# Query columns regrouped by group, head and token, tiles that begin at their group, and one 8 by 32 set of edge keys

## The chip, the cores and the metric

One Trainium2 chip, all 8 cores, one program. Four cores share each of the two batches; a core owns every fourth token of its batch (256 of 1024). Nothing is exchanged between cores. The metric is the device time in microseconds of the slowest core, as the median of several runs. Less is better.

## The reference, cut to what matters

```python
x = x + layernorm(attention(layernorm(x)))      # x: (2, 1024, 128) float32
x = x + layernorm(moe_ffn(layernorm(x)))        # 8 experts, top 2, plus a shared expert
# attention: 16 heads of 64, ONE key/value vector per token for all heads (k = v = x @ Wkv),
# one "null" key in front that every query sees: 1025 keys
sim  = q @ kv.T                                  # q scaled by 64 ** -0.5
attn = softmax(where(j > i + 1, -max, sim))      # key j is the token j - 1: causal, own token included
out  = (attn @ kv) @ Wout
```

## The kernel before, in words

Keys are laid in 8 tiles of 128 columns (`KB = 8`). Column 0 is the null key, so column 128·kb is the last key of the 128 tokens ahead of it. A core's 256 tokens are 8 groups of 32 (`GQ = 32`); group g owns the tokens whose diagonal lies in tile g. Heads are worked on in 4 quads of 4 heads (`QH = 4`), so a quad has 256 x 4 = 1024 query columns.

The order of the query columns in `q_split` and `q_hi` is token, then head (`queries_of`, L336: "p (t r a)", the inner index of one head pair's half is 4 floats away from the next token of the same head). The matmuls of `queries` (L728) leave the queries of two heads on 2 x 64 partitions of a PSUM bank; `high_queries` (L522, ScalarE, written at L527) copies each half to the rounded high part, `low_queries` (L1123, VectorE, written at L1128) takes the rest, PSUM minus high part, into partitions 64 to 127. For the first quad these are L527 with L1245 and L597. `copy_queries` (L530, L533) copies the high part once more.

The last key of a tile's predecessor belongs to the last token of its group as well. So each tile kb begins two tokens ahead of its group (`first_of = 32 kb - 2`), with a mask of 136 columns, and the key column 1024, which no tile holds, is a "fix" of one key by four query columns (L828 to L832, L634, L852 to L857, L462 to L467, L884 to L887).

A step is the scores of one or more tiles in two PSUM banks (1024 columns). Quads 1 and 2 have 6 steps each, tiles [0], [4, 7], [6, 5], [3], [2], [1]; quads 0 and 3 are cut in two blocks of 128 tokens, 6 steps too. Of a step TensorE does (`score`, L774) a matmul with the high keys (L799) and one with the low keys (L802) for every piece of a tile that lies in one bank, and a mask (L805). ScalarE takes the exponential (L614) into `psums` (tile 0) or `probs`; GpSimd adds `probs` to `psums` for the denominators (`add_up`, L380, L391; VectorE in the last block), and TensorE multiplies with the values (`weigh`, L835, L849). 

Between these, in an order written out by hand in `FILL` and `FIRST_FILL`, TensorE makes the row maxima of the next quad in 14 units ("max": L753 and the mask L756; VectorE reduces each at L1137), turns the maxima ("mt", L764; VectorE spreads them at L1159), makes the denominators of the quad before ("den", L770) and the queries of the quad after the next ("q", L735). All of these share three PSUM banks in turn (`take`, L713). VectorE has in its own queue, in that order, the maxima, the spreading, `normalize` of the quad before (two transposes L1167 and L1172, a reciprocal L1169, and the product `heads_out`, L1182), and `low_queries`. In quad 1 the means of L1196 and L1197 stand ahead of the maxima, and a cast at L1279 ahead of the first `normalize`; after quad 2's fill come L1200 and L1301, then `normalize` of quad 2, whose result the projection (L892) waits for.

GpSimd has besides `add_up` the low parts of the experts' weights, chunk by chunk (`low_experts`, L437, L439), placed after steps by `LOW_ON_POOL` and behind the loop over the steps. The keys of `HIGH_AT` and `DOWN_AT` place ScalarE's side of the weights by step number.

After the steps: the projection and its norm, the logits, then the up and down matmuls of the experts (L1034 to L1064), some 33 us that the change doesn't touch.

Of the kernel before, what the change touches and what calls it, by code (L numbers as in the profile page):

```python
# [7 lines left out]
F32 = mybir.dt.float32  # L8
F32R = mybir.dt.float32r
BF16 = mybir.dt.bfloat16  # L10
ALU = mybir.AluOpType
# [4 lines left out]
P = 128  # L16
CH = 512
EPS = 1e-5
MASKED = -1.0e38
# [21 lines left out]
def wide_parts(p, dh, experts, tiles, heads, group):  # L41

    def spans(sizes):
        ends = np.cumsum(sizes)
        return [(int(e) - n, int(e)) for e, n in zip(ends, sizes)]

    return spans([p, 2 * dh, experts, 1, tiles]), spans([p, heads * (group + 2), p + 2, heads])
# [12 lines left out]
def sandwich_layer(nc, x_own, x_keys, wq, wide_f, wide_b, wout, w_up, sw2, w2, select, out):  # L62
# [40 lines left out]
    steps = []  # L103
    for q in range(QUADS):
        if 0 < q < QUADS - 1:
            steps += [(q, [(kb, first_of[kb], TOK) for kb in tiles]) for tiles in ORDER]
        else:
            steps += [(q, [(kb, max(first_of[kb], t * P), (t + 1) * P) for kb, t in parts]) for parts in BLOCKED]
    S, SPQ = len(steps), len(ORDER)
    NPB = 3  # L110

    LQ = SPQ * (QUADS - 1)
    BLOCK_STEPS = sum(parts[0][1] == 0 for parts in BLOCKED)
# [8 lines left out]
    def has_fix(s):  # L122

        return any(kb == KB - 1 for kb, _, _ in steps[s][1])
# [3 lines left out]
    sums_after, step_no, slot_step, adds = {}, {}, [], 0  # L128
    for s in range(S):
# [4 lines left out]
        sums_after[s] = adds  # L134

# [19 lines left out]
    FILL = {0: ["max"] * 3, 1: ["max"] * 4, 2: ["max"] * 4, 3: ["max"] * 3, 4: ["mt", "den"], 5: ["q"]}  # L155
# [40 lines left out]
    with ExitStack() as ctx:  # L196
# [18 lines left out]
        identb, maskt, maskn, maskf = (wideb_sb[:, a:b] for a, b in parts_b)  # L215
# [13 lines left out]
        psums = sb("psums", [P, 2, 2, HALF])  # L229

        wq_raw = psums[:].rearrange("p q r n -> p (q r n)")[:, 0:HEADS * DH]
# [40 lines left out]
        silu_sb, hidden = sb("silu_sb", [P, 3, TOK]), probs[:].rearrange("p s r (c n) -> p (s r c) n", n=TOK)  # L272
# [26 lines left out]
        scores_ready, probs_ready, fix_ready = sem("scores_ready"), sem("probs_ready"), sem("fix_ready")  # L299
# [17 lines left out]
        KV_BANKS, V_BANKS = (scores[:, 1, 1, :], o_ps[:]), (o_ps[:], scores[0:1, 1, 1, 0:DH])  # L317
# [35 lines left out]
        HIGH_AT = {1: (0, 1), 3: (2,), 4: (3,), 7: (4,), 9: (5,), 13: (6,), 15: (7,)}  # L353
# [15 lines left out]
        DOWN_AT = {LQ - 5: (0,), LQ - 3: (1,), LQ - 1: (2, 3)}  # L369
# [10 lines left out]
        def add_up(eng, s):  # L380

            q, parts = steps[s]
            eng.wait_ge(probs_ready, s + 1)

            eng.wait_ge(av_done, (s if parts[0][0] == 0 else SPQ * q) + 1)
            off, n = 0, sums_after[s] - len(others(s))
            for kb, t0, t1 in others(s):
                w = QH // 2 * (t1 - t0)
                eng.wait_ge(summed, n) if n else None
                acc = psums[:, q % 2, :, QH // 2 * t0:QH // 2 * t1]  # L390
                eng.tensor_tensor(acc, acc, probs[:, step_no[s] % NPB, :, off:off + w], ALU.add).then_inc(summed, 1)  # L391
# [34 lines left out]
        def _(pool):  # L426
# [30 lines left out]
            for s in range(LQ):  # L457
                q = s // SPQ
                if others(s):
                    add_up(pool, s)  # L460
                if s % SPQ == SPQ - 1:

                    pool.wait_ge(summed, sums_after[s])
                    pool.wait_ge(fix_ready, q + 1)
                    last = psums[0:1, q % 2, :, HALF - QH // 2:HALF]
# [981 lines left out]
```

## Time and profile before

| | us |
|---|---|
| three runs | 145.71, 146.91, 161.42 |
| median | 146.91 |
| the profiled execution, its own time | 147.24 |
| its span, slowest core (core 2) | 145.4 |
| spans of the eight cores | 139.3 to 145.4 |
| busy in the span: TensorE / weight loads / VectorE / ScalarE / GpSimd | 130.3 / 88.8 / 99.4 / 84.4 / 79.7 |
| around the span (147.24 - 145.4) | 1.8 |

The engine times are of one profiled execution, on its slowest core. In the rows, PE is TensorE, PEld its weight load, DVE VectorE, ACT ScalarE, POOL GpSimd. "[1.43 <-DVE q_split L1128]" is the engine's idle time ahead of the row and what ended it. A matmul of 32-bit floats (L849, L770) shows as two instructions. Ends of matmuls are modelled, their starts are not.

### The profile page before, as it was taken

The numbers are of one execution on the slowest core, as the hardware profiler recorded it, in microseconds if no ns is written. First come the engines' busy times: TensorE is split into PE (matmuls) and PEld (weight loads), VectorE is DVE, ScalarE is ACT, GpSimd is POOL, SyncE is SP. The second block draws the span as 40 slices with busy tenths as digits, with TensorE's granted clock in tenths as the row PEclk, the third lists the DMA queues.
The fourth block names the chain that finished last, engine by engine and source line by source line (L and its number), as shares of the span: only waits on it lengthen the run. The fifth ranks groups of instructions, "written<-read, shape, count | busy, mean of one in ns | idle before, by whom it ended". The sixth has DMA issues, their size and how long they took to land.

```text
span 145.4 us, 2389 instructions; the slowest of 8 cores (139.3 to 145.4 us)
## 1 busy us (share of the span) xinstructions
PE 130.3 (90%) x826; PEld 88.8 (61%) x826; DVE 99.4 (68%) x221; ACT 84.4 (58%) x170; POOL 79.7 (55%) x82
## 2 busy tenths in 40 slices
PE   7629999997999989999599999879969999999980
PEld 2117535574657657545266546567839978999970
DVE  6555444368667797779536699977476746799942
ACT  4056869078651964429737462507267768796672
POOL 6032360029399979697057584905960099565910
PEclk9975865599999999999789999999999999999999
DMA  3899993003400330000000000000000000000001
GB/s 80 201 233 257 312 271 109 5 0 93 121 0 0 113 89 17 0 0 0 5 2 0 0 0 5 0 0 0 0 2 5 0 0 5 0 2 0 0 0 36
DMA packets 6429, 7.12 MB, mean 49 GB/s; under 512 B 362, under 2 KB 5546, under 8 KB 6418
## 3 DMA queue, kind: packets, MB, share of 16 engines
q1 hardware_dynamic: 6418, 6.99, 17.8%
q8 instruction: 6, 0.10, 0.3%
q14 instruction: 5, 0.04, 0.1%
HBM read 6.85 MB, written 0.13 MB: 48 GB/s over the span
## 4 chain that ended last, share of the span: by engine, by line
PE 65%; DVE 19%; ACT 7%; DMA 4%; issue 2%; SPq 1%; DVEq 0%
PE scores L1049 12%; PE misc L753 11%; PE o_ps L849 7%; PE o_ps L1062 5%; PE scores L799 5%; DMA wide_sb<-wide_f 4%; PE scores L802 4%; DVE heads_out L1182 3%; ACT q_split L527 3%; DVE q_split L1128 3%; PE scores L901 2%; PE misc L1082 2%; PE misc L756 2%; PE misc L849 2%; DVE den_t L1167 1%
## 5 line engine op out<-in xcount | busy, mean ns | idle before, releaser
L391 POOL TENSOR_TENSOR psums<-psums,probs 128x392 f32<-128x392 f32 (+8 forms) x29 | 31.3, 1079 | 16.5 <-issue 7.2
L1137 DVE TENSOR_REDUCE m_part<-misc 128x1 f32<-128x258 f32 (+5 forms) x56 | 26.0, 497 | 18.4 <-PE misc L756 9.5
L614 ACT ACTIVATE probs<-scores 128x904 f32<-128x904 f32 (+8 forms) x22 | 15.9, 722 | 23.5 <-PE scores L802 14.4
L495 POOL TENSOR_TENSOR probs<-probs,comb_wide 128x256 f32<-128x256 f32 x22 | 17.9, 841 | 12.9 <-ACT comb_wide L696 8.7
L753 PE MATMUL misc<-keys_both,q_split 128*128 128x384 f32 (+10 forms) x56 | 20.4, 420 | 3.8 <-DVE q_split L1128 3.3
L799 PE MATMUL scores<-q_split,keys_both 128*128 128x512 f32 (+6 forms) x54 | 20.4, 398 | 0.0
L753 PEld LDWEIGHTS misc<-keys_both,q_split 128*128 128x128 f32 (+1 forms) x56 | 10.7, 209 | 12.6 <-issue 4.8
L802 PE MATMUL scores<-q_hi,keys_both 128*128 128x512 f32 (+6 forms) x54 | 18.2, 352 | 0.0
L439 POOL TENSOR_TENSOR wu_lo<-wu_raw,wu_hi 128x752 fp32r<-128x752 f32 x8 | 14.3, 1788 | 6.3 <-ACT wu_hi L538 6.3
L1349 DVE TENSOR_TENSOR q_split<-probs,q_hi 128x256 fp32r<-128x256 f32 (+1 forms) x24 | 14.1, 609 | 3.0 <-ACT q_hi L684 2.9
L849 PE MATMUL o_ps<-probs,v_sb 128*64 128x196 f32 (+8 forms) x116 | 13.7, 347 | 0.0
L799 PEld LDWEIGHTS scores<-q_split,keys_both 128*128 128x128 f32 x54 | 10.5, 204 | 2.8 <-issue 2.7
L802 PEld LDWEIGHTS scores<-q_hi,keys_both 128*128 128x128 f32 x54 | 10.8, 199 | 0.6
L1343 DVE TENSOR_TENSOR probs<-silu_sb,scores 128x256 f32<-128x256 f32 (+1 forms) x23 | 9.2, 410 | 2.2 <-ACT silu_sb L673 2.2
L684 ACT ACTIVATE q_hi<-probs 128x256 fp32r<-128x256 f32 (+1 forms) x24 | 9.4, 412 | 1.6 <-POOL probs L495 1.5
L1049 PE MATMUL scores<-xo_hi,wu_hi 128*128 128x256 f32 (+1 forms) x46 | 9.8, 294 | 0.0
L673 ACT ACTIVATE silu_sb<-scores 128x256 f32<-128x256 f32 (+1 forms) x23 | 8.5, 378 | 1.7 <-PE scores L1049 1.4
L527 ACT ACTIVATE q_split<-misc 64x512 fp32r<-64x512 f32 x6 | 6.6, 1094 | 4.9 <-PE misc L735 4.9
L1049 PE MATMUL scores<-xo_lo,wu_hi 128*128 128x256 f32 (+1 forms) x46 | 9.3, 284 | 0.0
L1049 PE MATMUL scores<-xo_hi,wu_lo 128*128 128x256 f32 (+1 forms) x46 | 9.2, 282 | 0.0
L849 PEld LDWEIGHTS o_ps<-probs,v_sb 128*64 128x64 f32 x116 | 6.5, 136 | 4.4 <-issue 3.0
L614 ACT ACTIVATE psums<-scores 128x512 f32<-128x512 f32 (+1 forms) x6 | 4.4, 740 | 7.5 <-PE scores L805 5.0
(193 smaller groups left out, 279.3 us busy)
## 6 DMA issues: line engine op xcount, KB each, us to landing
wu_raw<-w_up SPq DMA_DIRECT2D x8, 376.0 KB, 5.7
wout_sb<-wout SPq DMA_DIRECT2D x1, 512.0 KB, 10.9
psums<-wq SPq DMA_DIRECT2D x1, 384.0 KB, 6.7
heads_out<-select SPq DMA_DIRECT2D x1, 280.0 KB
xk_sb<-x_keys SPq DMA_DIRECT2D x2, 128.0 KB, 3.0
xk_sb<-x_keys SPq DMA_DIRECT2D x1, 256.0 KB, 4.6
wide_sb<-wide_f SPq DMA_DIRECT2D x1, 136.5 KB, 5.8
psums<-wq SPq DMA_DIRECT2D x1, 128.0 KB, 5.5
```

The lines of the kernel that those rows point to most:

```text
L391: eng.tensor_tensor(acc, acc, probs[:, step_no[s] % NPB, :, off:off + w], ALU.add).then_inc(summed, 1)
L439: pool.tensor_tensor(wu_lo[:, :, chunk(c)], wu_raw[:, c % NRAW, :, :], wu_hi[:, :, chunk(c)].bitcast(F32), ALU.subtract).then_inc(up_low, 1)
L495: pool.tensor_tensor(hidden[0:rows, i % NH, :], hidden[0:rows, i % NH, :], comb_wide[0:rows, gate, :], ALU.mult).then_inc(scaled, 1)
L527: act.activation(queries_of(q_split, q, odd)[0:DH], bank[odd * DH:(odd + 1) * DH, :, :], ACT.Copy).then_inc(q_high, 1)
L614: return act.activation(dst.rearrange("p r (t a) -> p r t a", a=QH // 2), src, ACT.Exp)
L753: mm = pe.matmul(bank[:, 0:n], q_split[rows, q % 2, g * P:(g + 1) * P], k_hi[rows, c0:c0 + n], start=True, stop=True)
L799: pe.matmul(dst, k_hi[:, kb * P:(kb + 1) * P], q_split[:, par, cols], start=True, stop=False)
L802: mm = pe.matmul(dst, k_lo[:, kb * P:(kb + 1) * P], q_hi[:, par, cols], start=False, stop=True)
L849: mm = pe.matmul(bank[odd * DH:(odd + 1) * DH, dst], v_sb[:, kb, :], src, start=kb == 0, stop=False, skip_group_check=True)
L1049: mm = pe.matmul(up_bank(i)[0:rows, m, :], weights[:, m, c0:c0 + rows], tokens[:], start=m == 0 and weights is wu_hi and tokens is xo_hi, ...
L1137: dve.tensor_reduce(m_part[:, g, slot:slot + 1], misc[:, use_no["max", q, i] % MB, 0:n], AX_X, ALU.max).then_inc(unit_max, 1)
L1349: dve.tensor_tensor(hidden_lo[0:rows, i % NHS, :], hidden[0:rows, i % NH, :], hidden_hi[0:rows, i % NHS, :].bitcast(F32), ALU.subtract).th ...
```

## The change

The query columns of a quad run by group, head, token: 32 tokens of one head lie side by side. Each tile begins exactly at its group. The eight keys at columns 128, 256, ..., 1024 form one set: 8 keys by the 32 columns that are the last token of each group in each head, with a mask that keeps only the block diagonal. It comes at the end of a quad's last step (in the last quad in two halves). Two tiles now share a step where their columns make exactly or nearly 1024, so quads 1 and 2 have five steps, and there are 22 steps in place of 24. `probs` and `psums` lie in the same column order as the scores, and the parity of the heads is picked where TensorE reads them.

```diff
-    first_of = [max(0, GQ * kb - 2) for kb in range(KB)]
-    ORDER = [[0], [4, 7], [6, 5], [3], [2], [1]]
-    BLOCKED = [[(0, 0), (1, 0)], [(2, 0), (3, 0), (4, 0)], [(0, 1), (1, 1)], [(2, 1), (3, 1)], [(4, 1), (5, 1)],
-               [(6, 1), (7, 1)]]
+    ORDER = [[0], [1, 7], [2, 6], [3, 5], [4]]
+    BLOCKED = [[(0, 0), (1, 0), (3, 0)], [(2, 0)], [(0, 1), (1, 1)], [(2, 1), (3, 1)], [(4, 1), (6, 1)],
+               [(5, 1), (7, 1)]]
...
+    def edge_groups(s):
+        q = steps[s][0]
+        if s == start[q + 1] - 1:
+            return (KB // 2, KB) if q == QUADS - 1 else (0, KB)
+        return (0, KB // 2) if s == LQ + BLOCK_STEPS - 1 else None
...
-    FILL = {0: ["max"] * 3, 1: ["max"] * 4, 2: ["max"] * 4, 3: ["max"] * 3, 4: ["mt", "den"], 5: ["q"]}
+    FILL = {0: ["max"] * 4, 1: ["max"] * 5, 2: ["max"] * 5, 3: ["mt", "den"], 4: ["q"]}
...
-        v_sb, v_fix = sb("v_sb", [P, KB, DH]), sb("v_fix", [1, DH])
+        v_sb, v_edge = sb("v_sb", [P, KB, DH]), sb("v_edge", [KB, DH])
-        probs = sb("probs", [P, NPB, 2, HALF])
-        probs_fix = sb("probs_fix", [1, 2, QH])
+        probs = sb("probs", [P, NPB, COLS])
+        probs_edge = sb("probs_edge", [KB, 2, KB * QH])
...
-            return part[:, q % 2, :].rearrange("p (t r a) -> p r a t", r=2, a=QH // 2)[:, odd]
+            return part[:, q % 2, :].rearrange("p (g r a n) -> p r a g n", g=KB, r=2, n=GQ)[:, odd]
+        def parity_of(part, odd):
+            return part.rearrange("p (g r n) -> p g r n", r=2, n=GQ * QH // 2)[:, :, odd]
...
-        HIGH_AT = {1: (0, 1), 3: (2,), 4: (3,), 7: (4,), 9: (5,), 13: (6,), 15: (7,)}
+        HIGH_AT = {1: (0, 1), 3: (2,), 4: (3,), 7: (4,), 9: (5,), 12: (6,), 14: (7,)}
-        DOWN_AT = {LQ - 5: (0,), LQ - 3: (1,), LQ - 1: (2, 3)}
+        DOWN_AT = {LQ - 4: (0,), LQ - 2: (1,), LQ - 1: (2, 3)}
...
-                    last = psums[0:1, q % 2, :, HALF - QH // 2:HALF]
-                    pool.tensor_tensor(last, last, probs_fix[:, q % 2, :].rearrange("p (r a) -> p r a", r=2), ALU.add
-                                       ).then_inc(sums_ready, 1)
+                    ends = psums[0:KB, q % 2, GQ - 1::GQ]
+                    pool.tensor_tensor(ends, ends, probs_edge[:, q % 2, :], ALU.add).then_inc(sums_ready, 1)
...
-                    done = exponential(psums[:, q % 2, :, QH // 2 * t0:QH // 2 * t1], 0, first)
+                    done = act.activation(psums[:, q % 2, QH * t0:QH * t1], step_cols(s)[:, 0:first], ACT.Exp)
...
-                    mm = pe.matmul(bank[h * DH:(h + 1) * DH, :], key_scale[:], psums[:, q % 2, h, :], start=True,
-                                   stop=True, skip_group_check=True)
+                    mm = pe.matmul(bank[odd * DH:(odd + 1) * DH, :], key_scale[:], parity_of(psums[:, q % 2, :], odd),
+                                   start=True, stop=True, skip_group_check=True)
...
-                if has_fix(s):
-                    dst, last = step_cols(s)[0:1, at:at + QH], slice(COLS - QH, COLS)
-                    pe.matmul(dst, k_hi[:, N:N + 1], q_split[:, par, last], start=True, stop=False)
-                    pe.matmul(dst, k_lo[:, N:N + 1], q_hi[:, par, last], start=False, stop=True)
-                    mm = pe.matmul(dst, identb[0:1, 0:1], maskf[0:1, :], start=False, stop=True, skip_group_check=True)
+                if edge_groups(s):
+                    e0, e1 = (QH * g for g in edge_groups(s))
+                    dst, last = step_cols(s)[0:KB, at:at + e1 - e0], slice(GQ * e0 + GQ - 1, GQ * e1, GQ)
+                    pe.matmul(dst, k_hi[:, P:N + 1:P], q_split[:, par, last], start=True, stop=False)
+                    pe.matmul(dst, k_lo[:, P:N + 1:P], q_hi[:, par, last], start=False, stop=True)
+                    mm = pe.matmul(dst, identb[0:KB, 0:KB], maske[0:KB, e0:e1], start=False, stop=True,
+                                   skip_group_check=True)
...
-                        src = (probs[:, step_no[s] % NPB, odd, off:off + w] if kb else psums[:, q % 2, odd, dst])
+                    src = probs[:, step_no[s] % NPB, off:off + w] if kb else psums[:, q % 2, QH * t0:QH * t1]
...
+                    g0, g1 = edge_groups(s)
                     for odd in range(2):
-                        mm = pe.matmul(bank[odd * DH:(odd + 1) * DH, HALF - QH // 2:HALF], v_fix[:],
-                                       probs_fix[:, q % 2, odd * QH // 2:(odd + 1) * QH // 2], start=False,
-                                       stop=False, skip_group_check=True)
+                        mm = pe.matmul(bank[odd * DH:(odd + 1) * DH, P // 2 * g0 + GQ - 1:P // 2 * g1:GQ], v_edge[:],
+                                       edge_of(q, g0, g1, odd), start=False, stop=False, skip_group_check=True)
...
-                dve.tensor_tensor(heads_out[:, pairs, tokens], source.rearrange("p (t a) -> p a t", a=QH // 2),
-                                  inv[:, cols].rearrange("p (t a) -> p a t", a=QH // 2), ALU.mult).then_inc(o_done, 1)
+                heads, scale = [part.rearrange("p (g a n) -> p a g n", a=QH // 2, n=GQ) for part in (source, inv[:, cols])]
+                dve.tensor_tensor(heads_out[:, pairs, tokens].rearrange("p a (g n) -> p a g n", n=GQ), heads, scale,
+                                  ALU.mult).then_inc(o_done, 1)
...
-        mask_t = np.where(seen[:P, None] > per * (np.repeat(np.arange(GQ + 2), QH) - 2)[None, :] + c, MASKED, 0)
+        query = per * np.tile(np.arange(GQ), QH) + c
+        mask_t = np.where(seen[:P, None] > query[None, :], MASKED, 0)
+        mask_e = np.where((tile[-1] <= per * (GQ - 1) + c) & (np.repeat(np.eye(KB), QH, axis=1) > 0), 0, MASKED)
```

The denominators of the last quad get the edge in the same two halves (`denominators_of_edge`, four small matmul instructions each in place of L884 to L887 once), the masks of a tile are 128 columns in place of 136, and the steps that gate `take`, `spread_rows` and `add_up` are found from lists in place of multiples of six.

## Rows read from the trace of the kernel before

**Rows 1.** Spans and granted TensorE clock of all cores

```profile
core 2: 145.4 us, clock 0.930
core 3: 139.3 us, clock 0.976
```

**Rows 2.** Busy time by stretch, core 2 (stretch, then PE, PEld, DVE, ACT, POOL, clock)

```profile
20.00:30.00 10.00, 10.00 (x37) 5.49 (x37) 4.06 (x9) 6.08 (x11) 0.60 (x2) 0.52 0.31 93
...
82.95:95.31 12.36, 11.23 (x75) 5.99 (x74) 11.63 (x14) 6.10 (x10) 8.69 (x9) 1.00 0.01 1
68.96:70.56 1.60, 0.00 (x1) 0.01 (x1) 1.51 (x2) 1.60 (x4) 0.00 (x0) 1.00 0.00 0
70.56:74.00 3.44, 3.44 (x10) 1.41 (x11) 0.72 (x2) 1.14 (x2) 0.34 (x1) 0.51 0.02 5
```

**Rows 3.** Who waited for whom: us in total, times, longest

```profile
PE misc L753 <- DVE q_split L1128: 3.3, 3, 1.6
PE misc L892 <- DVE heads_out L1182: 1.1, 1, 1.1
```

**Rows 4.** Groups by line and shape: count, busy us, mean ns

```profile
L527 ACT ACTIVATE q_split<-misc 64x512 fp32r<-64x512 f32 x6 | 6.6, 1094 | 4.9 <-PE misc L735 4.9
...
L1128 DVE TENSOR_TENSOR q_split<-misc,q_split 64x512 fp32r<-64x512 f32 x6 | 6.5, 1082 | 1.0 <-ACT q_split L527 0.7
...
L614 ACT ACTIVATE psums<-scores 128x1024 f32<-128x1024 f32 x2 | 2.0, 1024 | 0.1
...
L1121 DVE TENSOR_TENSOR early<-scores,early 128x512 fp32r<-128x512 f32 x2 | 1.4, 692 | 0.7 <-ACT early L520 0.7
...
L584 ACT ACTIVATE keys_both<-scores 128x512 fp32r<-128x512 f32 x1 | 0.6, 604 | 1.0 <-PE scores L916 1.0
```

**Rows 5.** Pieces of the scores in quad 1 (start us, duration us)

```profile
49.84 0.25 PE L799 MATMUL scores<-q_split,keys_both 128*128 128x8 f32 x1
...
50.06 0.31 PE L799 MATMUL scores<-q_split,keys_both 128*128 128x136 f32 x1
...
56.53 0.48 PE L799 MATMUL scores<-q_split,keys_both 128*128 128x512 f32 x1
...
57.12 0.31 PE L799 MATMUL scores<-q_split,keys_both 128*128 128x136 f32 x1
```

**Rows 6.** Order of time around the queries of quad 1

```profile
33.30 2.23 ACT L527 ACTIVATE q_split<-misc 64x512 fp32r<-64x512 f32 x2 [0.90 <-PE misc L735]
...
33.63 0.69 DVE L1159 TENSOR_TENSOR q_hi<-misc,wide_sb 8x512 fp32r<-8x512 f32 x1 [0.48 <-PE misc L764]
...
34.44 2.21 DVE L1128 TENSOR_TENSOR q_split<-misc,q_split 64x512 fp32r<-64x512 f32 x2
...
36.71 0.33 PE L753 MATMUL misc<-keys_both,q_split 128*128 128x130 f32 x1 [1.43 <-DVE q_split L1128]
```

**Rows 7.** The same around the queries of quad 2

```profile
48.68 2.21 DVE L1128 TENSOR_TENSOR q_split<-misc,q_split 64x512 fp32r<-64x512 f32 x2 [0.73 <-ACT q_split L527]
...
50.95 0.33 PE L753 MATMUL misc<-keys_both,q_split 128*128 128x130 f32 x1 [0.27 <-DVE q_split L1128]
...
54.10 1.76 DVE L1137 TENSOR_REDUCE m_part<-misc 128x1 f32<-128x130 f32 x5
54.45 0.52 PEld L753 LDWEIGHTS misc<-keys_both,q_split 128*128 128x128 f32 x2 [0.58 <-DVE m_part L1137]
54.45 0.71 PE L753 MATMUL misc<-keys_both,q_split 128*128 128x256 f32 x2 [0.43 <-DVE m_part L1137]
```

**Rows 8.** Order of time from quad 1's turned maxima to quad 2's first values

```profile
62.64 0.39 PE L764 MATMUL misc<-wide_sb,m_all 128*8 128x128 f32 x2
...
67.57 0.71 DVE L1182 TENSOR_TENSOR heads_out<-o_sb,inv 128x512 f32<-128x512 f32 x1
...
68.32 2.18 DVE L1128 TENSOR_TENSOR q_split<-misc,q_split 64x512 fp32r<-64x512 f32 x2
...
70.56 0.47 PE L753 MATMUL misc<-keys_both,q_split 128*128 128x130 f32 x1 [1.60 <-DVE q_split L1128]
```

**Rows 9.** GpSimd and VectorE after quad 2's turned maxima

```profile
86.41 1.79 POOL L439 TENSOR_TENSOR wu_lo<-wu_raw,wu_hi 128x752 fp32r<-128x752 f32 x1
86.48 2.28 DVE L1182 TENSOR_TENSOR heads_out<-o_sb,inv 128x512 f32<-128x512 f32 x1
...
93.02 2.15 DVE L1182 TENSOR_TENSOR heads_out<-o_sb,inv 128x512 f32<-128x512 f32 x1
```

More of the change, by code:

```diff
@@ L120, in others, with first_tile_of @@
         return [part for part in steps[s][1] if part[0]]
-    def has_fix(s):
-        return any(kb == KB - 1 for kb, _, _ in steps[s][1])
+    def first_tile_of(s):
+        q, end = steps[s][0], steps[s][1][0][2]
+        return next(i for i in range(start[q], start[q + 1]) if steps[i][1][0][0] == 0 and steps[i][1][0][2] == end)
+    def edge_groups(s):
[3 more added lines that the diff above has]
+        return (0, KB // 2) if s == LQ + BLOCK_STEPS - 1 else None
     sums_after, step_no, slot_step, adds = {}, {}, [], 0
+    edges_after, edges = {}, 0
     for s in range(S):
@@ L791, in score @@
-                    end, col = at + QH * (t1 - t0), QH * t0
+                    end, col, masked = at + QH * (t1 - t0), QH * t0, t0 == GQ * kb
                     while at < end:
                         n = min(end, (at // CH + 1) * CH) - at
-                        made.append((kb, step_cols(s)[:, at:at + n], slice(col, col + n), mask, min(masked, n)))
-                        at, col, masked = at + n, col + n, 0
-                def high(kb, dst, cols, mask, masked):
-                    pe.matmul(dst, k_hi[:, kb * P:(kb + 1) * P], q_split[:, par, cols], start=True, stop=False)
@@ L801, in low, with high @@
-                def low(kb, dst, cols, mask, masked):
+                        made.append((kb, step_cols(s)[:, at:at + n], slice(col, col + n), masked, at % CH == 0))
+                        at, col, masked = at + n, col + n, False
+                def high(kb, dst, cols, masked, first):
+                    pe.matmul(dst, k_hi[:, kb * P:(kb + 1) * P], q_split[:, par, cols], start=first, stop=False,
+                              skip_group_check=True)
+                def low(kb, dst, cols, masked, first):
@@ L837, in weigh @@
                 pe.wait_ge(probs_ready, s + 1)
-                if s % SPQ == 0 and q:
+                if place[s] == 0 and q:
                     pe.wait_ge(o_copied, q)
@@ L975, in _ @@
             for s, (q, _) in enumerate(steps):
-                pos = s % SPQ
-                if pos == SPQ - 1:
+                pos, last = place[s], s == start[q + 1] - 1
+                if last:
                     make(q, pos, slice(None))
@@ L981, in _ @@
                     score(s + 1)
-                if pos < SPQ - 1:
+                if not last:
                     make(q, pos, slice(0, 2))
@@ L985, in _ @@
                     weigh(s)
-                if pos < SPQ - 1:
+                if not last:
                     make(q, pos, slice(2, None))
@@ L1263, in _ @@
                     find_mean(x_mean[:], x_sb[:])
-                for pos in range(SPQ):
+                for pos in range(start[q + 1] - start[q]):
                     for kind, of, i in fill_of(q).get(pos, []):
```

159 lines of the change are left out of this document (82 added, 77 removed).

## The prediction

> **What bounds the kernel now.** I read the cores first, then the stretches, the waits, and the order of time at each place where a wait stands. The eight cores do the same work in 139.3 to 145.4 us, and the longest has one of the lower granted clocks, 0.930 [rows 1]: the slowest core is one whose TensorE spent longer at 1.2 GHz. From 20 to 30 us TensorE is shown busy throughout at 0.52 of the clock [rows 2]. So between the change's first instruction (near 16 us) and the projection, TensorE's own queue sets the time, except where it stands still. There the waits view names two things that end on the path: TensorE waits three times, 3.3 us in all, for the low part of the queries, and once, 1.1 us, for `heads_out` [rows 3]. From 82.95 to 95.31 VectorE is busy 11.63 of 12.36 us [rows 2], an unbroken chain from the turned maxima of quad 2 to that `heads_out`. The reader is to see three sorts of time: matmul issue, two queue-long waits on VectorE, and clock.
>
> **The copies of the queries.** A copy of 64x512 into `q_split` takes 1094 ns on ScalarE and 1082 ns on VectorE. The same number of columns out of PSUM, rounded the same way but written side by side, takes 604 ns (L584) and 692 ns (L1121). The exponential, which in the old order reads and writes pieces of two floats, takes 1024 ns for 1024 columns, the full rate [rows 4]. So what doubles the copy is single floats 16 bytes apart, not rearrangement as such; in the new order 32 floats lie side by side. I take 0.60 and 0.69 us. Ends: no gain (1.09 and 1.08), or these. The distance to the contiguous rows is nil in shape but for the partitions (64 for 128), so I take that end.
>
> The Trainium skill explains it ("Advanced Engine Details and Errata", "Memory Cachelines"): accesses that move to a new 16-byte line each time pay, two or more in a line don't. With the trace this agrees, 1094 against 604 ns. The same section says that PSUM has lines of two floats and that matmuls slow down significantly on any non-contiguous PSUM pattern. That speaks against the change: the edge matmuls write every 32nd column. No row here shows such a write.
>
> For these edge writes my own bounds: four instructions of 16 columns in `weigh` per quad, where four of 2 columns stood. Even at one column per 10 ns, far beyond the 0.22 us for a pair of 8 columns [rows 5], it is 4 x 0.16 = 0.6 us per quad, 2.6 us in all; at the price of the fix's matmuls it is nothing. I take nothing, and keep the 2.6 us for the range: 145.2 at that end.
>
> **First transition, quad 0 to 1.** ScalarE copies from 33.30, VectorE's two low parts start at 34.44 behind the spreading (33.63 + 0.69 = 34.32), and TensorE starts at 36.71 after 1.43 us idle [rows 6]. New: ScalarE's first ends at 33.9, so VectorE starts at 34.35 and ends at 34.35 + 2 x 0.69 = 35.75; 36.71 - 35.8 = **0.9 us**. TensorE still waits 0.5 us then.
>
> **Second transition, and quad 1 to its maxima.** The low parts end at 50.89, and TensorE idles 0.27 us; with the means behind them VectorE reaches its maxima at 54.10, and TensorE stands 0.43 us for a bank [rows 7]. New: ScalarE saves 0.5 and VectorE 0.4 on its second, so the low parts end near 49.7 and the first wait goes. The means begin 1.2 us earlier and end near 52.9. But `FILL` now wants a fourth maximum right after the first `weigh`, before the next score, near 52.5: some 0.6 us of wait against 0.43. Together 0.27 + 0.43 - 0.6 = 0.1 us.
>
> Then the scores. In a middle quad 14 pairs (high, low) become 12 and 4664 columns 4608; the masks stay 8, the three matmuls of the fix become three of 32 columns. A pair of 8 columns costs 50.06 - 49.84 = 0.22 us; one of 512 behind a mask costs 57.12 - 56.53 = 0.59, against 2 x 512 / 2.4 GHz = 0.43 [rows 5]: a step's start or a mask leaves some 0.1 that is not columns. Two pairs less is 0.44, 56 columns twice 0.05, one start less 0.1: 0.6 us per middle quad. The values need the same 16 products; their columns fall by 1%. Quad 1: 0.1 + 0.6 = **0.7 us**. In quad 0 one pair goes (13 to 12): **0.2 us**.
>
> **Quad 1 from the turned maxima.** From 62.64 VectorE works without a pause (spreading, cast, `normalize`, low parts) until 68.32 + 2.18 = 70.50, and TensorE, whose work of that stretch ends at 68.96, starts at 70.56 [rows 2, 8]. VectorE loses 2 x 0.39 = **0.8 us** of it. TensorE's own work shrinks by about 0.3, so the wait is 1.1 us in place of 1.6. Next bound is the same chain, so nothing of TensorE's shortening counts here.
>
> **Quad 2 to its maxima.** Same fill and scores, no means: **0.6 us**.
>
> **From there to `heads_out`.** TensorE gains nothing by itself: VectorE's chain of 12.36 us decides [rows 2]. In it two products take 2.28 and 2.15 us, where the one at 67.57 took 0.71; the first starts 0.07 us behind a GpSimd instruction of 1.79 us and ends 0.56 us behind its end (88.76 against 88.20) [rows 8, 9]. VectorE waited for GpSimd, then worked. So 1.57 + 1.44 = 3.0 us of the chain are collisions. In the new order the turned maxima come ahead of the quad's last but one `weigh`, and what GpSimd has left then is the sum of [3, 5], of [4] and the edge: it starts the next chunk about 2.5 us after the maxima turned, against 86.41 - 82.95 = 3.5. The first product starts 3.5 us after, so it meets the last 0.8 of the chunk in place of all of it: 1.0 saved. The second depends on details; I leave it. TensorE's floor for this stretch is 11.2 busy, less one step's boundary, plus the edge's extra half (some 0.4): about 11. So at most 1.4 can be had, and if the first is met in full, 0. Or one collision more, wout's centring (L1200) or the means, -1.5. I take **1.1 us**.
>
> The Trainium skill has this as a lock ("SBUF — State Buffer", "Who interferes with whom"): the VectorE instruction with two SBUF inputs and the GpSimd instruction hold a shared pair of ports for a whole instruction, and whoever is first wins. The 0.56 us above agree. By it a VectorE instruction can also hold up GpSimd's sums, by as long as its own 0.7 us; that is one way into rival (a), at the price given there.
>
> **The end.** The last step has 512 columns in place of 400, the one before 768 in place of 904; the exponential of the last grows by 112 columns (0.1 us), the values and denominators by 56 columns in four instructions each (0.2), VectorE's last sum shrinks by 136 columns (0.14), and one start and 24 columns come off the scores. The edge's sum in GpSimd replaces one of 1x4 and has slack. **0 us**, within 0.3. The loads and weight copies of ScalarE and GpSimd keep their place within the quads, one step earlier by number, and SP's queue waits only on GpSimd's chunks; nothing is moved past it.
>
> **Sum.** 0.9 + 0.2 + 0.7 + 0.8 + 0.6 + 1.1 = 4.3 us. Against the profiled execution's own time, 147.24 (span 145.4 and 1.8 around it), 142.9; that execution stood 0.3 above the median of the runs, so 142.6.
>
> **Rivals.**
> *(a) The gain stops at VectorE.* Everything that TensorE saves in quads 1 and 2 runs into VectorE's queue: the fourth maximum waits longer, the chain behind quad 2's maxima keeps both collisions or takes one more. For it: 11.63 of 12.36 us busy. Against: the stretches in front are full of TensorE. It loses 1.1 and 1.5 more: 142.6 + 2.6 = 145.2 us.
> *(b) Slower: TensorE's clock.* After the wait of 1.6 us the clock fell to 0.51 for 3.44 us, at a cost of 3.44 x 0.49 = 1.7 us [rows 2], and the 20 to 30 us stretch ran at 0.52, 4.8 us lost. The new first step holds three tiles, the maxima stand in runs of five, and waits lie elsewhere; if the slowest core keeps 1.2 GHz until 40 us in place of 30, it loses 5 us: 142.6 + 5 = 147.6. It decides from 4.3 us lost, 8.8 us more at the low clock. Against: the first transition's wait shrinks.
> *(c) The fall at 70 us doesn't come,* as the wait before it is 1.1 in place of 1.6: 142.6 - 1.7 = 140.9. Against: the slowest of eight is picked, and other cores fall elsewhere.
> *(d) The copies aren't faster* (the cost is the 64 partitions, or the type): 0.9, 0.3 and 0.8 go, 144.6.
>
> **How the numbers follow.** Forecast 0.57 (its own range 141.2 to 144.3), (a) 0.15, (b) 0.07, (c) 0.13, (d) 0.08. The measurement tells about 2% from no change, so below 144.0 is faster and above 149.8 slower: of the forecast 0.50, all of (c), and a little of (a) and (d), 0.67; slower needs 14 us more at the low clock or a further mechanism, 0.05; 0.28 between. The range takes in (c) down to 140.0 and (a), up to 146.8, and leaves out (b).
>
> **What would show it.** L527 near 600 ns and L1128 near 690; TensorE's wait for `q_split` under 1.8 us in place of 3.3; 24 score pairs in the two middle quads in place of 28; the turned maxima of quad 1 about 1.8 us earlier (at 60.8) on a core of like clock; from the turned maxima of quad 2 to the projection 11.3 us in place of 12.4, with one `heads_out` product under 1.6 us. Wrong it is if the copies keep 1.1 us, if a wait on `m_part` exceeds 1.5 us, if edge matmuls show 100 ns or more apiece between starts, or if the slowest core's clock is below 0.91.

## The result, and the profile after

| | before | after |
|---|---|---|
| median, 20 runs each on the same chip | 147.58 us | 145.36 us |
| ratio, 95% interval | | 0.9898 [0.9862, 0.9934] |
| profiled execution, its own time | 147.24 us | 146.37 us |
| span of the slowest core | 145.4 (core 2) | 144.6 (core 5) |

By the ratio the kernel became 1.0% faster, some 1.5 us (the medians are 2.2 apart), where 4.3 were forecast. (In the profiled execution after, cores 0 to 3 took 1.9 us more in the median than cores 4 to 7; what is said of a wait below holds for cores of both groups.)

The first view is the groups by line and shape, after, with busy us and mean ns. These lines answer to [rows 4].

```profile
L547 ACT ACTIVATE q_split<-misc 64x512 fp32r<-64x512 f32 x6 | 3.6, 593 | 5.9 <-PE misc L751 5.8
...
L1153 DVE TENSOR_TENSOR q_split<-misc,q_split 64x512 fp32r<-64x512 f32 x6 | 4.1, 690 | 0.4 <-ACT q_split L547 0.2
...
L961 PE MATMUL scores<-q_split,minus_ident 64*128 64x512 f32 x2 | 0.7, 447 | 0.0
```

The copies cost what was forecast (0.60 and 0.69 us). The waits view, after, answers to [rows 3]:

```profile
PE misc L769 <- DVE q_split L1153: 2.9, 2, 2.3
PE misc L769 <- DVE m_part L1162: 2.2, 1, 2.2
```

The wait for `heads_out` is gone. The first transition, in the order of time, answers to [rows 6]: 0.65 us of idle time in place of 1.43.

```profile
31.08 0.33 PE L769 MATMUL misc<-keys_both,q_split 128*128 128x130 f32 x1 [0.65 <-DVE q_split L1153]
```

But there now stands a wait of 2.2 us for a maximum, and the longest wait for the queries has grown from 1.6 to 2.3 us. Both stand where an instruction of VectorE lies beside one of GpSimd and takes longer than elsewhere; I call this a meeting. The order of time, core 5, leads to the first of them (start, duration, idle before):

```profile
44.35 1.79 POOL L460 TENSOR_TENSOR wu_lo<-wu_raw,wu_hi 128x752 fp32r<-128x752 f32 x1
...
45.13 1.04 DVE L1223 TENSOR_SCALAR w_mean<-w_mean 128x8 f32<-128x8 f32 x1
...
46.62 2.60 POOL L412 TENSOR_TENSOR psums<-psums,probs 128x896 f32<-128x896 f32 x2 [0.47 <-ACT probs L644]
46.66 2.05 DVE L1223 TENSOR_SCALAR x_mean<-x_mean 128x2 f32<-128x2 f32 x1
...
48.74 1.09 DVE L1162 TENSOR_REDUCE m_part<-misc 128x1 f32<-128x130 f32 x3
49.09 0.29 PEld L769 LDWEIGHTS misc<-keys_both,q_split 128*128 128x128 f32 x1 [2.31 <-DVE m_part L1162]
49.09 0.58 PE L769 MATMUL misc<-keys_both,q_split 128*128 128x256 f32 x1 [2.18 <-DVE m_part L1162]
```

Two instructions of VectorE that scale 8 and 2 columns take 1.04 and 2.05 us, and each ends where an instruction of GpSimd ends (45.13 + 1.04 = 46.17 against 44.35 + 1.79 = 46.14; 48.71 against 48.69, the end of the first of the two sums that began at 46.62). In the kernel before they took 0.17 and 1.23 us: the second stood beside a shorter sum, of 520 columns, there. The maxima stand behind them in VectorE's queue, and `FILL` has TensorE want the fourth one before its next score. The second place is quad 1's end:

```profile
62.49 0.26 POOL L487 TENSOR_TENSOR psums<-psums,probs_edge 8x32 f32<-8x32 f32 x1
62.53 2.93 DVE L1305 CAST sel<-heads_out 40x1792 fp32r<-40x1792 f32 x1
62.71 1.79 POOL L460 TENSOR_TENSOR wu_lo<-wu_raw,wu_hi 128x752 fp32r<-128x752 f32 x1
...
68.00 1.41 DVE L1153 TENSOR_TENSOR q_split<-misc,q_split 64x512 fp32r<-64x512 f32 x2
...
69.46 0.48 PE L769 MATMUL misc<-keys_both,q_split 128*128 128x130 f32 x1 [2.27 <-DVE q_split L1153]
```

The cast took 1.37 us in the kernel before, 2.93 here beside GpSimd's chunk, and everything up to the low parts of the queries is 1.56 us later for it. It begins 0.04 us behind GpSimd's edge sum (L487), an instruction of 0.26 us that the change made larger (8x32, where the fix was 1x4), the chunk follows the edge sum without a gap, and the cast ends some 0.95 us behind the chunk. So it is on seven of the eight cores. On core 7 the cast began 0.33 us ahead of the edge sum:

```profile
59.85 1.20 DVE L1305 CAST sel<-heads_out 40x1792 fp32r<-40x1792 f32 x1
60.18 0.99 POOL L487 TENSOR_TENSOR psums<-psums,probs_edge 8x32 f32<-8x32 f32 x1
```

Here the edge sum took 0.99 us, the cast 1.20, and TensorE waited 0.54 us for the queries. This second meeting turns on a few tenths of a microsecond. The stretches, core 5 (columns as in [rows 2]), show what stood behind both waits, and two that went well:

```profile
20.00:30.00 10.00, 9.96 (x67) 6.57 (x67) 6.95 (x15) 7.62 (x15) 3.46 (x4) 1.00 0.27 75
49.09:55.00 5.91, 5.91 (x23) 3.63 (x23) 2.06 (x5) 1.96 (x2) 2.15 (x3) 0.50 0.01 3
69.46:75.00 5.54, 5.54 (x17) 2.99 (x18) 1.61 (x4) 0.46 (x1) 2.34 (x2) 0.50 0.01 3
83.10:94.63 11.53, 11.53 (x86) 6.71 (x86) 8.28 (x14) 5.19 (x12) 7.53 (x8) 1.00 0.01 1
```

After each wait TensorE ran at 1.2 GHz, on core 5 for all of these 5.9 and 5.5 us: some 2.9 and 2.8 us lost by clock, more than the waits themselves (on six of the eight cores the first fall was shorter and cost some 1.5 us). From 20 to 30 us core 5 runs at full clock, and so do all eight cores, where five of eight stood at 0.52 to 0.68 before [rows 2].

The starts of four TensorE instructions (first maxima, turned maxima of quads 1 and 2, projection) cut the span into parts; core 3 of before and core 7 of after are their kernels' fastest. The column "full clock" takes each part of before from a core whose clock didn't fall in it (cores 7, 6 and 3). Experiment 3, below, has both edits that take the meetings away; experiment 9 only shifts GpSimd's chunks.

| part, us | before, core 2 | before, core 3 | before, full clock | after, core 5 | after, core 7 | experiment 3, core 1 | experiment 9, core 4 |
|---|---|---|---|---|---|---|---|
| until the first maxima | 16.9 | 15.1 | | 16.8 | 15.6 | 16.8 | 16.9 |
| to quad 1's turned maxima | 45.7 | 41.5 | 41.4 | 44.0 | 42.5 | 38.6 | 38.6 |
| to quad 2's turned maxima | 20.3 | 20.3 | 18.8 | 22.3 | 17.6 | 17.2 | 18.0 |
| to the projection | 12.4 | 12.3 | 12.3 | 11.5 | 11.5 | 12.4 | 11.5 |
| to the end | 50.1 | 50.1 | 50.1 | 50.0 | 50.0 | 50.0 | 50.0 |

Each kernel's two cores differ by falls of the clock, so the slowest core mixes them. At full clock the three middle parts are 72.5 us before, 68.2 in experiment 3 and 68.1 in experiment 9: without the meetings and without falls of the clock the change is worth some 4.4 us (with what the edits themselves give). Up to quad 1's turned maxima core 7 of after is 1.0 us longer than core 3 of before: 3.9 us over experiment 3, of which the wait is 2.2 and the mean clock of 0.83 over ten microseconds 1.7.

### The profile page after: what moved, and what is told of

Same layout as the page of the kernel before. It is cut to its first block, busy times and chain, and to the rows that moved or that the text cites. A ratio compares the mean times of both kernels' runs of the same rounds, so it can differ in the third digit from the quotient of the medians.

```text
span 144.6 us, 2359 instructions; the slowest of 8 cores (137.2 to 144.6 us)
## 1 busy us (share of the span) xinstructions
PE 126.6 (88%) x815; PEld 88.0 (61%) x815; DVE 96.1 (66%) x221; ACT 79.6 (55%) x169; POOL 78.1 (54%) x80
## 4 chain that ended last, share of the span: by engine, by line
PE 59%; DVE 14%; POOL 7%; issue 6%; DMA 5%; ACT 5%; SPq 1%; POOLq 1%; DVEq 0%
PE misc L769 10%; PE o_ps L869 9%; POOL probs L515 7%; PE scores L813 6%; PE scores L1074 6%; DMA wide_sb<-wide_f 5%; PE scores L817 5%; DVE q_split L1153 3%; PE misc L869 2%; DVE sel L1305 2%; DVE m_part L1162 2%; PE misc L772 2%; PE scores L926 2%; PE misc L1107 1%; PE scores L936 1%
## 5 line engine op out<-in xcount | busy, mean ns | idle before, releaser
L412 POOL TENSOR_TENSOR psums<-psums,probs 128x512 f32<-128x512 f32 (+6 forms) x27 | 29.9, 1106 | 23.1 <-issue 11.6
L644 ACT ACTIVATE probs<-scores 128x512 f32<-128x512 f32 (+3 forms) x20 | 15.3, 768 | 27.4 <-PE scores L820 21.5
L515 POOL TENSOR_TENSOR probs<-probs,comb_wide 128x256 f32<-128x256 f32 x22 | 17.9, 837 | 12.9 <-ACT comb_wide L712 8.7
L769 PEld LDWEIGHTS misc<-keys_both,q_split 128*128 128x128 f32 (+1 forms) x56 | 11.7, 221 | 11.5 <-issue 3.6
L813 PE MATMUL scores<-q_split,keys_both 128*128 128x512 f32 (+3 forms) x48 | 18.3, 409 | 0.0
L817 PE MATMUL scores<-q_hi,keys_both 128*128 128x512 f32 (+3 forms) x48 | 16.9, 379 | 0.0
L869 PE MATMUL o_ps<-probs,v_sb 128*64 128x256 f32 (+6 forms) x108 | 13.9, 373 | 0.0
L869 PEld LDWEIGHTS o_ps<-probs,v_sb 128*64 128x64 f32 x108 | 7.1, 142 | 6.8 <-issue 5.2
L813 PEld LDWEIGHTS scores<-q_split,keys_both 128*128 128x128 f32 x48 | 9.7, 211 | 1.2 <-issue 0.5
L817 PEld LDWEIGHTS scores<-q_hi,keys_both 128*128 128x128 f32 x48 | 10.0, 209 | 0.6 <-issue 0.2
```

Source lines behind the costliest of these rows:

```text
L412: eng.tensor_tensor(acc, acc, probs[:, step_no[s] % NPB, off:off + w], ALU.add).then_inc(summed, 1)
L515: pool.tensor_tensor(hidden[0:rows, i % NH, :], hidden[0:rows, i % NH, :], comb_wide[0:rows, gate, :], ALU.mult).then_inc(scaled, 1)
L644: done = act.activation(probs[:, step_no[s] % NPB, 0:total(parts) - first], step_cols(s)[:, first:total(parts)], ACT.Exp)
L769: mm = pe.matmul(bank[:, 0:n], q_split[rows, q % 2, g * P:(g + 1) * P], k_hi[rows, c0:c0 + n], start=True, stop=True)
L813: pe.matmul(dst, k_hi[:, kb * P:(kb + 1) * P], q_split[:, par, cols], start=first, stop=False, skip_group_check=True)
L817: mm = pe.matmul(dst, k_lo[:, kb * P:(kb + 1) * P], q_hi[:, par, cols], start=False, stop=True, skip_group_check=True)
```

## The experiments

Each is timed against the kernel before on one chip; the ratio has its 95% interval. Theory A: the missing gain is in the two meetings of VectorE with GpSimd. Its rivals: B, the clock falls anyway and the waits aren't what costs; C, VectorE's chain behind quad 2 takes back what is won; or it is VectorE's work as such, or the shorter steps. D: most of the price of a long wait is the clock behind it. E: the early fall (near 20 us) came from the 0.27 us of idle time ahead of the first maxima; F: it came from matmuls that read the old order slowly.

**1. The means of `wout` and `x` behind the loop over the steps** (kernel after, `a_means`).

```diff
-                if q == 1:
-                    find_mean(w_mean[:], wout_sb[:])
-                    find_mean(x_mean[:], x_sb[:])
...
+            find_mean(w_mean[:], wout_sb[:])
+            find_mean(x_mean[:], x_sb[:])
             without_mean(wout_sb[:], wout_sb[:], w_mean[:], PAIRS).then_inc(wout_centered, 1)
```

> The changed kernel with the means of wout and x taken out of the head of quad 1 and put behind the loop over the quads, ahead of their use. Theory A (two new meetings of VectorE and GpSimd instructions in quad 1 hold TensorE for 2.2 and 2.3 us, where 0.6 and 1.1 were forecast): TensorE's 2.2 us wait for a maximum in quad 1 goes (0.3 or less stays), and the time falls by 1.5 to 2.5 us, ratio to the kernel before about 0.977. Rival B (the clock falls come anyway, the wait is not what costs): the wait goes and the time falls by under 0.7 us, ratio 0.985 to 0.990. Rival C (VectorE's chain behind quad 2 takes it back, as the means cost 2.0 us there): the wait for heads_out returns with over 1 us and the ratio is about 0.987.

137.70 us, ratio 0.9357 [0.9305, 0.941]. The waits view no longer has the wait for a maximum, and the one for the queries fell as well: the cast now begins 0.7 us ahead of the edge sum, no longer lies beside a chunk and takes 1.6 us:

```profile
PE misc L769 <- DVE q_split L1153: 1.6, 2, 0.9
```

One edit undid both meetings, and the clock was 1.00 on all cores from 25 to 95 us. The gain is far over the 2.2 us of the wait, and over what was expected (0.977). A part of C came: TensorE waits 0.8 us for `heads_out`.

**2. The cast of `sel` on ScalarE, behind step 7** (kernel after, `a_sel`).

```diff
-                                dve.tensor_copy(sel[:].rearrange("e g n -> e (g n)"), sel_raw).then_inc(sel_ready, 1)
...
+                if s == 7:
+                    act.wait_ge(sel_loaded, 16)
+                    act.activation(sel[:].rearrange("e g n -> e (g n)"), sel_raw, ACT.Copy).then_inc(sel_ready, 1)
```

> The changed kernel with the cast of the selection matrix on ScalarE behind step 7 in place of VectorE's queue after quad 1's maxima. Theory A: VectorE's chain from quad 1's turned maxima to the low queries shortens by the cast's 2.9 us; TensorE's wait of 2.3 us for the queries of quad 3 goes, and the fall of the clock behind it at 70 us on the slower cores; time down by 2 to 3 us, ratio about 0.975. Rival B: down by under 0.7 us.

139.91 us, 0.9515 [0.9475, 0.9556]. The waits and two stretches, core 1:

```profile
PE misc L772 <- DVE m_part L1165: 2.2, 1, 2.2
PE misc L772 <- DVE q_split L1156: 0.6, 1, 0.6
```

```profile
45.00:55.00 10.00, 7.81 (x41) 4.64 (x40) 6.93 (x11) 5.46 (x6) 6.36 (x5) 0.83 0.14 41
65.00:75.00 10.00, 10.00 (x65) 6.21 (x64) 5.66 (x12) 7.34 (x10) 5.73 (x5) 1.00 0.01 2
```

The wait that was left alone keeps its fall of the clock (0.66 to 0.83 on all eight cores), the one that was shortened lost it (1.00 on all).

**3. Both edits** (`a_both`).

> Both edits in the changed kernel. Theory A: neither wait over 0.6 us is left between quad 0 and the projection, the two savings add to 4 us or a little more, ratio about 0.962. Rival B: ratio 0.98 or above. Rival C: TensorE's wait before the projection returns, ratio near 0.972.

137.00 us, 0.9322 [0.9281, 0.9363], spans of 133.3 to 135.0. The clock is 1.00 on all cores in the 20 to 30, 45 to 55 and 65 to 75 us stretches. It is hardly faster than 1, which had both effects already. All three gave more than expected (0.977, 0.975, 0.962), since the expectations had too little for the clock. It isn't free: from quad 2's turned maxima to the projection it takes 12.35 us, as before, since one `heads_out` product meets a chunk (1.30 us) and TensorE waits 0.8 us for it.

**4. Both edits in the kernel before** (`b_both`, the cast behind step 10 there).

> Both edits in the kernel before (the cast on ScalarE behind step 10). There the cast met nothing (1.4 us) and the means cost TensorE 0.4 us. Theory A: the wait of 1.6 us at quad 2's end of the queries shrinks to about 0.3, the 0.4 goes, together about 1.5 us, ratio 0.988 to 0.992; more (0.98) if the clock's fall behind the 1.6 us wait goes too. The quotient of the two kernels with both edits is then the worth of the change without its two meetings: 0.972 by the forecast's remaining terms (4.3 us).

145.24 us, 0.9796 [0.9706, 0.9886]. The edits are worth 2% without the change and 5.8% with it (0.9322 over 0.9898). By the quotient of 3 and 4, 0.9322 / 0.9796 = 0.952 (0.943 by their medians), the change without its meetings is worth 5 to 6% as timed, not 1%. Not all of it is the change's own work: five of eight cores of this version still have the early fall, in version 3 none. On its core 1, which has no fall there, the three middle parts take 71.9 us (40.6, 17.9 and 13.4) against 68.2: 3.7 us, 2.6%, and the rest of the 8.2 us between the medians is mostly clock. This version keeps longer waits:

```profile
PE misc L756 <- DVE q_split L1131: 2.5, 3, 1.4
PE misc L895 <- DVE heads_out L1185: 1.8, 1, 1.8
```

**5. The same waits filled with matmuls** (kernel after, `a_warm`): 8 matmuls whose result nobody reads, ahead of each of the two waits; nothing else is moved.

```diff
+                if q == 2 and i == 3:
+                    keep_warm(8, scores[:, start[1] % 2, 0, :])
...
+                    if q == 3:
+                        keep_warm(8, take(("max", q, i)))
                     pe.wait_ge(q_low if whole else q_high, 2 * (q + 1))
```

> The changed kernel, nothing moved; TensorE gets 8 dummy matmuls of 512 columns ahead of each of its two long waits in quads 1 and 2 (1.7 of the 2.2 and 2.3 us; a bank that is free there). The waits stay as long. Theory D (each wait costs itself, about 2 us, and then as much again in the clock that falls behind it, 1.7 or 3.4 us by core): no clock under 1.00 between 45 and 75 us, and 3 to 5 us less than the changed kernel, ratio 0.955 to 0.97. Rival (the waits alone cost, the clock would fall anyway): ratio 0.99 as before.

140.05 us, 0.9475 [0.9409, 0.9541]: 5.3 us under the kernel after by the medians. The first wait only changed its form (order of time, TensorE, core 5):

```profile
46.25 1.89 PE L930 MATMUL scores<-key_scale 128*128 128x512 bf16 x8
48.59 0.39 PE L773 MATMUL misc<-keys_both,q_split 128*128 128x256 f32 x1 [0.45 <-DVE m_part L1166]
```

All cores keep 1.00 in the three stretches. From the first maxima to quad 1's turned maxima it is now 41.0 us on every core, where after had 42.5 to 44.0 with a wait as long (2.2, here 1.89 + 0.45): 1.5 to 2.9 us were clock, and what is left over version 3, 2.4 us, is the wait. So D holds for the first wait. The second is no such test, as it didn't stay as long: with the clock kept, the cast began 0.66 us ahead of the edge sum on all cores and took 1.5 us. The 5.3 us hold both.

**6. More dummy matmuls ahead of the first maxima** (kernel before, `b_warm`).

```diff
-    WARM = (12, 3, 1, 8, 3, 1)
+    WARM = (12, 5, 1, 8, 3, 1)
```

> The kernel before with five dummy matmuls in place of three ahead of the first maxima, which fills TensorE's 0.27 us of idling there. In the kernel before five cores of eight fell to half clock near 20 us, in the changed one none. Theory E (the idle stretch ahead of the first maxima sets off the fall, and the faster copies removed it): at most one core falls near 20 us, the time drops by 2 to 3 us, ratio 0.98 to 0.985. Rival F (it is the two matmuls of L936, which read single floats 16 bytes apart and take 1.16 us, 0.73 in the new order): the falls stay on about five cores, ratio 0.998 to 1.003.

The idle time meant is this one (order of time, kernel before, core 1); the kernel after has none there.

```profile
16.13 0.32 PE L753 MATMUL misc<-keys_both,q_split 64*128 64x130 f32 x1 [0.27 <-ACT q_split L527]
```

146.33 us, 0.9818 [0.9743, 0.9894]. The early fall is on two of eight cores, where it was on five. E has at most part of it, and F isn't excluded: these two cores fell without any idle time from 16 to 18 us, core 2 of the kernel before fell with 0.1 us, and its cores 1, 3 and 7 had their 0.27 us and no fall.

**7. None there, in version 3** (`ab_gap`: that number 0).

> The changed kernel with both edits, without the three dummy matmuls ahead of the first maxima, so that TensorE idles some 0.4 to 0.7 us there. Theory E: falls to half clock near 20 us on several cores, 3 us or more, ratio 0.945 to 0.955. Rival F: no falls, ratio 0.93.

140.87 us, 0.954 [0.9463, 0.9617], 3.9 us over version 3. On cores 1 and 6 alone the early fall came back (spans of 139.8 and 138.4, the other six 132.2 to 134.2). Order of time and stretches of core 1:

```profile
17.30 0.32 PE L772 MATMUL misc<-keys_both,q_split 64*128 64x130 f32 x1 [0.56 <-DVE q_split L1274]
```

```profile
16.00:19.00 3.00, 2.44 (x12) 1.53 (x12) 1.57 (x4) 2.22 (x5) 1.22 (x2) 1.00 1.07 316
19.00:29.00 10.00, 10.00 (x35) 5.22 (x34) 4.20 (x9) 4.61 (x9) 1.96 (x3) 0.52 0.39 119
```

Half a microsecond of idle time there brings the fall to some cores, with no slow reads, so idle time alone can do it. Why only on two is open, as all eight had it.

**8. Version 3 with a dead second copy beside each copy of the queries** (`ab_copy2`): the price of the old copies, without the old order.

```diff
                     act.activation(queries_of(q_split, q, odd)[0:DH], bank[odd * DH:(odd + 1) * DH], ACT.Copy)
+                    act.activation(comb_wide[0:DH, 2 * n:2 * n + 2, :].rearrange("p c n -> p (c n)"),
+                                   query_bank(q)[odd * DH:(odd + 1) * DH], ACT.Copy)
```

and the like on VectorE.

> The changed kernel with both edits, with a second copy beside each copy of the queries on the path (a dead one from the same bank, ScalarE and VectorE), so that each pair costs about the old 1.1 to 1.2 us. My price of the faster copies was 0.9 at the first transition, 0.3 at the second, 0.8 at the third: the time rises by 1.5 to 2.5 us, ratio 0.942 to 0.948, if no clock falls; with the fall near 20 us (theory E) by 3 to 5, ratio 0.955 to 0.965.

146.26 us as the median of 6 runs, without an interval: 9 us over version 3, far outside both figures. The copy's doubles took 0.59 and 0.69 us as meant, and the waits for the queries are 4.0 us in 3; but the clock fell on three cores early and on five near 70 us. The size is not to be read as a price of copies alone, only the direction: a chain made longer pays by wait and by clock.

**9. GpSimd's chunks one step away** (kernel after, `a_pool`; VectorE's queue is untouched).

```diff
-    LOW_ON_POOL = {3: 2, 5: 3, 8: 4, 10: 5}
+    LOW_ON_POOL = {3: 2, 4: 3, 8: 4, 12: 5}
```

> The changed kernel with two of GpSimd's chunks of the low weights at other steps: chunk 3 behind step 4 in place of 5, chunk 5 behind step 12 in place of 10. VectorE's queue is untouched. Theory A says that the meeting, not the work, makes VectorE late: the cast of the selection takes 1.4 us in place of 2.9 and TensorE's wait for the queries of quad 3 falls from 2.3 to about 0.8 us; the mean of wout takes 0.2 in place of 1.0, and the 2.05 us of x's mean, which meets GpSimd's sum of 896 columns, stays, so the wait for a maximum falls only from 2.2 to about 1.4. Falls of the clock behind 70 us vanish, near 50 us perhaps. Ratio 0.95 to 0.975. If it is VectorE's own work that is too long, the waits and the ratio stay as in the changed kernel, 0.99.

137.15 us, 0.9351 [0.9256, 0.9446]. VectorE, core 4:

```profile
45.19 0.17 DVE L1223 TENSOR_SCALAR w_mean<-w_mean 128x8 f32<-128x8 f32 x1
...
45.85 0.19 DVE L1223 TENSOR_SCALAR x_mean<-x_mean 128x2 f32<-128x2 f32 x1
...
57.24 1.61 DVE L1305 CAST sel<-heads_out 40x1792 fp32r<-40x1792 f32 x1
```

The same instructions in the same order on VectorE: 0.17 and 0.19 us in place of 1.04 and 2.05, the cast 1.61 in place of 2.93. The meeting is shown as the cause, not VectorE's work and not the shorter steps. The expectation missed one thing: the scaling of `x_mean` was to keep its 2.05 us, but as nothing held up its predecessor it ended 0.6 us before the sum began (46.67), so the gain is larger than expected (0.95 to 0.975). As fast as version 3, by two numbers.

**10. One maximum fewer ahead of the next score, one more later** (kernel after, `a_fill`).

```diff
-    FILL = {0: ["max"] * 4, 1: ["max"] * 5, 2: ["max"] * 5, 3: ["mt", "den"], 4: ["q"]}
+    FILL = {0: ["max"] * 3, 1: ["max"] * 5, 2: ["max"] * 6, 3: ["mt", "den"], 4: ["q"]}
```

> The changed kernel with three maxima in place of four in the first step of quads 1 and 2, and six in the third (3, 5, 6). TensorE asks for the fourth maximum behind a score and a weigh later, 1.2 us or more: its wait of 2.2 us shrinks to 1.0 or less; the wait of 2.3 us for the queries stays. Time down by about 1 us if no clock falls near 50 us hang on it, by 2.5 to 4 if they do; ratio 0.965 to 0.98.

138.51 us, 0.9452 [0.9376, 0.9528]. The waits, core 1:

```profile
PE misc L769 <- DVE m_part L1162: 1.5, 3, 1.0
PE misc L769 <- DVE q_split L1153: 1.1, 2, 0.6
```

Two thirds of the wait for a maximum are left, in three pieces of 1.0 us at most, and no core's clock fell behind them. One long wait costs more than the same in pieces. But the wait for the queries, which was to stay at 2.3 us, fell to 0.6 as well: the cast, 1.09 us here, began 0.05 us ahead of the edge sum. So the gain, larger than expected, holds both.

**11. The kernel before with a kept clock** (`b_fill`: `WARM[1]` 5, and 6 dummy matmuls in the waits for the queries of quads 1 and 3).

> The kernel before with TensorE's three longest idle stretches filled by dummy matmuls: five in place of three ahead of the first maxima, six in the wait of 1.4 us and six in that of 1.6 us for the queries. Nothing else is changed. Falls of the clock in 25 to 40 us and 65 to 75 us vanish, near 20 us two cores of eight keep one. If the clock is most of what separates the kernel before from the changed one with both edits (7%), the ratio is 0.96 to 0.97; with the copies and the steps at their bare price it is 0.98 or above.

144.14 us, 0.9827 [0.9727, 0.9926]; the clock is 1.00 on all cores from 30 to 95 us, and 0.66 on two of eight from 20 to 30. A better clock alone is worth 1.7% here. Of the 7.1 us between this and version 3 by the medians (0.9322 / 0.9827 = 0.949), 4.5 are found between cores of like clock (core 2: 41.5, 18.8 and 12.4 us in the middle parts, against 38.6, 17.2 and 12.4), which is the change's own work (shorter copies, fewer pieces) with what the two edits give; the rest is mostly the early fall, 2.9 us on the slowest core.

## Why the prediction was wrong

- **Copies: as forecast**, 593 and 690 ns. *First transition:* 0.65 us of wait left (0.5 forecast, 1.43 before). Not counted: the two matmuls for the queries' remainder read the same order, and L961 takes 0.7 us, 1.2 before.
- **Edge matmuls: as forecast.** Of the values, the four writes to every 32nd column take 0.29 us in all (L876, 65.53), so the bound of 0.6 per quad wasn't touched.
- **"The means begin 1.2 us earlier and end near 52.9 ... some 0.6 us of wait": this step failed.** I moved VectorE's instructions earlier and kept their durations. At the new place GpSimd was in a chunk and then in a sum, and the wait was 2.2 us. My own sign of a wrong forecast, a wait on `m_part` over 1.5 us, came. Experiment 9, which moves only GpSimd's chunk, has no such wait left.
- **"the wait is 1.1 us in place of 1.6": this step failed** in the same way, by the cast: 2.3 us. For quad 2 I had read GpSimd's rows [rows 9], for quad 1 not, and the edge sum, which the prediction gave slack, is what the cast ran into. The excess of the two, 1.6 + 1.2 = 2.8 us, is what the result lacks, but only because the clock's terms, below, cancelled.
- **Quad 2's maxima to `heads_out`: near in size**, 11.53 us (11.3 forecast), by another bound. The first product met only the last 0.2 us of a chunk and the second nothing (0.76 and 0.69 us), where I had left one a part of its meeting and the other all of it, and TensorE's own work took over from VectorE's chain.
- **The clock was a rival and should have been terms of the sum.** Each wait of over 2 us drew some 2.9 us behind it on core 5, against 1.7 behind the 1.6 us of before [rows 2]; and the early fall, 4.3 us on the slowest core before by the parts (45.7 against 41.4), disappeared. The first cost came, the second gain came, neither was in the sum, and on the two slowest cores they nearly cancelled (5.9 us before, about 6 after), which is luck. So the small remainder of 1.5 us is a balance of large terms. At full clock and without the meetings the gain is the 4.4 us of the table (3.7 by experiment 4, where both kernels have the edits), near the 4.3 of the sum, though not term by term: up to quad 1's turned maxima 2.8 us (1.8 forecast), from there to quad 2's 0.8 (1.4), to the projection 0.8 (1.1). Timed on the slowest core it is 5 to 6%, as the early fall goes with it.
- **Rivals.** Half of (a) happened, "the fourth maximum waits longer". Its other half, that the chain behind quad 2's maxima keeps its collisions, didn't, and the wait at quad 1's end wasn't in it. That its 145.2 is near 145.36 is chance: the prices were put elsewhere, and the clock's two large terms, which it didn't have, cancelled. (b) named the clock as the danger, but at 30 to 40 us, where nothing fell. (c) didn't come on the slowest core, nor (d) on any.

The Trainium skill ("SBUF — State Buffer", "Who interferes with whom") calls the ports that VectorE and GpSimd share an exclusive lock, which whoever issues first holds for its whole instruction, and has the cast and the scaling (`tensor_scalar`) among the instructions that can take it. The trace agrees. Both scalings end within 0.05 us of GpSimd's instruction. The cast ends some 0.95 us behind the end of the GpSimd instruction that was under way, on every core of the kernels before and after and of experiments 1, 5, 9 and 11, whatever its length (1.20 to 2.93 us), and where it came first the edge sum waited (0.99 us in place of 0.26). What it took on the seven cores is the rest of the edge sum and all of the chunk behind it: GpSimd's next instruction came ahead of the waiting cast. The Trainium skill, "TensorE: Matmul & The Clock Gate" ("A second HAM failure mode: psum-queue depth-cycling"), says of another kernel with many short idle times that its throughput is degraded by the cost of falling and climbing again between bursts; the 1.5 to 2.9 us of clock behind 2.2 us of wait (experiment 5) agree.

Open: why falls of the clock take some cores and spare others with the same idle time (two of eight in 7, four of seven after the second wait), and which part of the early fall the slow reads had.

## What to carry to other kernels

When an edit moves one engine's chain, lay its new times over the other engine's rows at every place, small instructions included: a scaling of two columns can cost two microseconds next to a GpSimd sum, and a cast that comes 0.04 us behind a short sum can wait for the long instruction behind that sum too. Count a TensorE wait with the clock behind it, and look whether the wait can be split, filled, or moved off by shifting the other engine's work by a step; two numbers in a schedule were worth 8 us here. And compare parts of the span on cores of like clock before judging a change by the slowest core: the same edit was worth 1% with its collisions and 5% without, and some 3% between cores at full clock.

## What the runs showed of the hardware

- A VectorE instruction with one SBUF input of 128x2 takes 0.19 us alone and 2.05 us beside GpSimd's 128x896 sum; the cast of 40x1792 takes 1.09 us with no GpSimd instruction under way (experiment 10), and else ends some 0.95 us behind the end of the one under way: 1.20 to 1.61 us behind the rest of a sum or chunk, 2.93 behind an edge sum and the chunk that followed it.
- Single waits of 0.95 to 1.03 us (experiments 9 and 10) had no fall of the clock behind them on any core; of 1.4 us, on one of eight (before); of 1.6 us, on six of eight (before); of 1.75 us, on two of eight (experiment 4, ahead of the projection); of 2.2 us, on all eight (after); of 2.3 us, on four of the seven that had it. Yet 0.56 us near 17 us was followed by one on two cores in experiment 7: the length of the wait alone doesn't decide.
- TensorE, too, reads single floats 16 bytes apart more slowly: two matmuls of 64x512 took 1.2 us together in the old order and 0.7 in the new.
